# Expert stages with seven-for-eight up-going products over pairs of token tiles

## The diff under test

In the expert stages the up-going products are taken as two by two block products over a pair of token tiles. A matrix (512 by 256: one half of the shared expert's, or one gate or up matrix) and a pair of tiles (512 channels by 2 times 512 tokens) are each cut into blocks, two by two. Instead of eight block products, seven are made, of sums and differences of the blocks; a block product is two multiplications of 128x128 by 128x512. VectorE makes the sums of the weights (four operations of 128x256 a matrix, `weight_sums`) and of the tokens (four of 128x1024 a pair, `token_sums`); one of the latter writes over a part of `xnt`. ScalarE copies the first product out of PSUM (twice for an up matrix, with the two biases), the others gather in three banks, and VectorE adds the parts together (five operations of 128x512 a matrix, `join`). The routing weight now multiplies the gate's silu (`weigh`), and `hide` makes the product with up. The down-going products of the pair's first tile go along with the groups, as before; those of the second tile all follow at the end of the pair, out of a buffer that holds that tile's hidden values of all eight groups. Weights of up and down matrices come from DRAM by rings of 3 and 4, each matrix once a pair. In the delta stage the short jobs that stood ahead of `solve_u` in five of sixteen slots stand behind it, and by the existing rule for slots with a filler there, the third quarter of the long job moves behind `state_step` in those slots.

The diff, cut to its core:

```diff
 HC = FH // P
 SC = D // P
+SG = SC // 2
+GROUPS = SG + NR
+MATS = SG + 2 * NR
+WRING, DRING = 3, 4
 FT = 512
 FN = T // FT
+PAIRS = FN // 2
...
+def matrix(m):
+
+    p, i = divmod(m, MATS)
+    return (p, i, "S") if i < SG else (p, SG + (i - SG) // 2, "GU"[(i - SG) % 2])
+
+
+def ups_before(m):
+    return NR * (m // MATS) + max(m % MATS - SG, 0) // 2
+
+
+def silus_before(m):
+    return 4 * (m - ups_before(m))
+
+
+def down_index(p, side, g):
+    return (2 * p + side) * GROUPS + g
+
+
...
+        ts = sb("token_sums", [P, 3, 2, FT])
         wr = sb("wrouter", [P, KC, NE])
         br = sb("brouter", [P, NE])
...
-        wt = sb("weights_t", [P, T])
-        wb = sb("weights_b", [P, 2, NR, FT])
-        act_g = sb("act_g", [P, 2, FT])
-        hid = sb("hidden", [P, 2, FT])
+        wt = sb("weights_t", [P, FN, P])
+        wb = sb("weights_b", [P, 2, 2, FT])
+        tmp = sb("partial", [P, 4, FT])
+        act_g = sb("act_g", [P, HC, 2, FT])
+        hid_a = sb("hidden_a", [P, 2, HC, FT])
...
+        (w_in, bd_in, wr_in, wt_out, order, logits_ps, logits_out, logits_turned, logits_max, exp_ready, probs_ready, wt_ps,
+         wt_ready, acc_ps, acc_read, stored, product, copied, added, summed, tokens_summed, silued, weighed, hidden,
+         down_done) = (sem(tag + n) for n in names)
+        wd_in = [sem(tag + f"wd_in{n}") for n in range(DRING)]
+        wb_in = [sem(tag + f"wb_in{n}") for n in range(2)]
         wt_dram = nc.dram_tensor(tag + "weights_by_expert", [NT, NE, P], F32).ap()
         x_dram = store_to.rearrange("(n p) d -> n p d", p=P)
+        BA, BB, BC = 0, 1, 2
...
+                def load_mat(m):
+                    if m < PAIRS * MATS:
+                        sp.wait_ge(product, 7 * (m - WRING) + 7)
+                        sp.dma_start(wm[:, m % WRING, 0:4], dram["wmats"][m % MATS]).then_inc(wm_in[m % WRING], 16)
+
+                def load_down(q):
+                    if q < FN * GROUPS:
+                        if q >= DRING:
+                            sp.wait_ge(down_done, q - DRING + 1)
+                        sp.dma_start(wd[:, q % DRING], dram["wdowns"][q % GROUPS]).then_inc(wd_in[q % DRING], 16)
+
...
+                def multiply(m, bank, block, moving, fresh, last_of):
+                    for k in range(2):
+                        ins = pe.matmul(ps[:, bank, :], wm[:, m % WRING, block, k, :], moving[:, k, :],
+                                        start=(fresh and k == 0), stop=(last_of and k == 1), skip_group_check=True)
+                    ins.then_inc(product, 1)
+
+                def products(m):
+                    p, g, kind = matrix(m)
+                    first_of_pair = m % MATS == 0
+                    b11, b21 = xnt[:, 0:2, tokens(p, 0)], xnt[:, 2:4, tokens(p, 0)]
+                    t3, b22 = xnt[:, 0:2, tokens(p, 1)], xnt[:, 2:4, tokens(p, 1)]
+                    pe.wait_ge(wm_in[m % WRING], 16 * (m // WRING + 1))
+                    if m > 0:
+                        if matrix(m - 1)[2] == "U":
+                            pe.wait_ge(hidden, 4 * ups_before(m - 1) + 1)
+                        else:
+                            pe.wait_ge(silued, silus_before(m - 1) + 1)
+                    multiply(m, BA, 0, b11, True, False)
+                    if m > 0:
+                        pe.wait_ge(added, 5 * (m - 1) + 4)
+                    if first_of_pair:
+                        pe.wait_ge(tokens_summed, 4 * p + 2)
+                    pe.wait_ge(summed, 4 * m + 2)
+                    multiply(m, BB, 5, ts[:, 1], True, False)
+                    if m > 0:
+                        pe.wait_ge(added, 5 * (m - 1) + 5)
+                    multiply(m, BC, 4, ts[:, 0], True, False)
+                    if m == 0:
+                        turn_logits()
+                    if first_of_pair:
+                        pe.wait_ge(tokens_summed, 4 * p + 3)
+                    pe.wait_ge(summed, 4 * m + 3)
+                    pe.wait_ge(added, 5 * m + 1)
+                    multiply(m, BB, 2, t3, False, False)
+                    pe.wait_ge(copied, m + 1)
+                    multiply(m, BA, 1, b21, False, True)
+                    if first_of_pair:
+                        pe.wait_ge(tokens_summed, 4 * p + 4)
+                    pe.wait_ge(added, 5 * m + 2)
+                    multiply(m, BB, 3, ts[:, 2], False, True)
+                    pe.wait_ge(summed, 4 * m + 4)
+                    pe.wait_ge(added, 5 * m + 3)
+                    multiply(m, BC, 6, b22, False, True)
+
+                def down(p, side, g):
+                    q, last_mat = down_index(p, side, g), group_mats(p, g)[-1]
+                    pe.wait_ge(wd_in[q % DRING], 16 * (q // DRING + 1))
+                    if g < SG:
+                        pe.wait_ge(silued, silus_before(last_mat) + 3 + side)
+                    else:
+                        pe.wait_ge(hidden, 4 * ups_before(last_mat) + 3 + side)
+                    if q == 0:
                         pe.wait_ge(logits_max, 1)
-                    if v == SC:
-                        pe.wait_ge(wd_in, 16)
+                    for c in range(HC):
+                        hid = (hid_a[:, g % 2, c], hid_b[:, g, c])[side]
+                        for i in range(4):
+                            if g == 0 and c == 0 and q > 0:
+                                pe.wait_ge(acc_read, 4 * (2 * p + side - 1) + i + 1)
...
-                for v in range(1, ALL):
-                    up(v)
-                    if v == SC:
-                        pe.wait_ge(probs_ready, 1)
-                        pe.transpose(ps[:, 3, 0:P], pw[:, :, :].rearrange("p i e -> p (i e)"),
-                                     cst[:, K_ID:K_ID + P]).then_inc(wt_ps, 1)
-                    down(v - 1)
-                down(ALL - 1)
+                products(0)
+                for p in range(PAIRS):
+                    for g in range(1, GROUPS):
+                        for m in group_mats(p, g):
+                            products(m)
+                        down(p, 0, g - 1)
+                        if p == 0 and g == 1:
+                            turn_weights()
+                    down(p, 0, GROUPS - 1)
+                    bias(2 * p)
+                    for g in range(GROUPS):
+                        down(p, 1, g)
+                        if g == 0 and p + 1 < PAIRS:
+                            products(MATS * (p + 1))
+                    bias(2 * p + 1)
 
             @block.scalar
             def _(act):
                 act.wait_ge(logits_ps, 1)
-                act.activation(act_g[:, 0, :], ps[:, 4, :], ACT.Copy).then_inc(logits_out, 1)
+                act.activation(lgt, ps[:, 4, :], ACT.Copy).then_inc(logits_out, 1)
                 act.wait_ge(w_in, 16 * 3)
-                for v in range(ALL):
-                    n, c = units[v % NU]
-                    b = v % 2
-                    if v == 2:
+                for m in range(PAIRS * MATS):
+                    p, g, kind = matrix(m)
+                    act.wait_ge(product, 7 * m + 1)
+                    if m > 0:
+                        act.wait_ge(added, 5 * (m - 1) + 4)
+                    if kind == "U":
+                        c = HC * (g - SG)
+                        act.activation(first_a, ps[:, BA, :], ACT.Identity, bias=bu[:, c:c + 1])
+                        act.activation(first_b, ps[:, BA, :], ACT.Identity, bias=bu[:, c + 1:c + 2]).then_inc(copied, 1)
+                        continue
+                    act.activation(first_a, ps[:, BA, :], ACT.Copy).then_inc(copied, 1)
+                    if m == 1:
                         act.wait_ge(logits_max, 1)
                         act.activation(pw[:, :, :], lg[:, :, :], ACT.Exp).then_inc(exp_ready, 1)
-                    act.wait_ge(up_ps[b], v // 2 + 1)
-                    if n < NR:
-                        if v >= 2:
-                            act.wait_ge(hid_ready[b], v // 2)
-                        act.activation(act_g[:, b, :], ps[:, 2 * b, :], ACT.Silu,
-                                       bias=bg[:, n * HC + c:n * HC + c + 1]).then_inc(gate_ready[b], 1)
-                    else:
-                        if v >= 2:
-                            act.wait_ge(hid_read[b], v // 2)
-                        act.activation(hid[:, b, :], ps[:, 2 * b, :], ACT.Silu,
-                                       bias=bs[:, c:c + 1]).then_inc(hid_ready[b], 1)
+                    table, c0 = (bs, HC * g) if kind == "S" else (bg, HC * (g - SG))
+                    out_a = hid_a[:, g % 2] if kind == "S" else act_g[:, :, 0]
+                    out_b = hid_b[:, g] if kind == "S" else act_g[:, :, 1]
+                    act.wait_ge(product, 7 * m + 5)
+                    if kind == "S" and p > 0:
+                        act.wait_ge(down_done, down_index(p - 1, 0, GROUPS - SG + g) + 1)
+                    if kind == "G":
+                        act.wait_ge(hidden, 4 * ups_before(m))
+                        if m == SG:
```

(214 more changed lines are left out.)

191 lines of the change are left out of this document (75 added, 116 removed).

## What the kernel has to compute

```python
def _L0_ffn_ref(x, ...):          # x normalized, T = 2048, d = 512, n = 6 routed experts, h = 256
    ...
    w = probs[:, :n] * routed_mask              # softmax over 8 gate scores, top 6
    g = jnp.einsum('td,ndh->tnh', xf, Wgate) + bgate
    u = jnp.einsum('td,ndh->tnh', xf, Wup) + bup
    h = jax.nn.silu(g) * u
    eo = jnp.einsum('tnh,nhd->tnd', h, Wdown) + bdown
    routed_out = jnp.einsum('tnd,tn->td', eo, w)
    share = jax.nn.silu(xf @ Ws_up + bs_up) @ Ws_down + bs_down   # Ws_up 512 x 512
    return (routed_out + share).reshape(b, s, d)
...
x = x + attention_a(_layernorm(x))
x = x + ffn(_layernorm(x))
x = x + attention_b(_layernorm(x))      # the delta rule: a scan over tokens, state 128 x 128 a head
x = x + ffn(_layernorm(x))
```

## The kernel as it stood

| what | us |
|---|---|
| measured, median of 3 | 3580.24 |
| the profiled execution's own time | 3582.45 |
| its span in the profile | 3580.5 |
| TensorE (PE) busy | 3398.0 (95%) |
| TensorE weight loads (PEld) busy | 1633.0 (46%) |
| VectorE (DVE) busy | 1885.3 (53%) |
| ScalarE (ACT) busy | 1435.6 (40%) |
| GpSimd (POOL) busy | 125.2 (3%) |

### One profiled run, no edit

The page is one execution under the profiler, slowest core; times in us unless marked ns, Lnnn a source line. Parts: engine busy times, 40 slices in busy tenths (PEclk is TensorE's granted clock), DMA queues, the critical chain, the costliest instruction groups (busy, mean ns, idle before and its releaser), DMA issues. The chain is left out here.

```text
span 3580.5 us, 85211 instructions
## 1 busy us (share of the span) xinstructions
PE 3398.0 (95%) x37232; PEld 1633.0 (46%) x37232; DVE 1885.3 (53%) x3186; ACT 1435.6 (40%) x3321; POOL 125.2 (3%) x457
## 2 busy tenths in 40 slices
PE   7989999996889999999999999999999869999999
PEld 4444444443445444444545454444545434444444
DVE  2321111114787778778877978787888431111111
ACT  2020000003457656766675576567666531000000
POOL 0000000000000000000000000000000000000000
PEclk9999999998989999999999999999999969999999
DMA  4030010004101111121111211111211033000000
GB/s 167 0 99 0 30 30 0 12 0 155 35 29 32 51 54 38 38 67 43 41 52 38 64 35 49 41 38 40 67 40 35 14 133 99 29 1 30 0 12 12
DMA packets 84626, 156.70 MB, mean 44 GB/s; under 512 B 8872, under 2 KB 34856, under 8 KB 80416
## 3 DMA queue, kind: packets, MB, share of 16 engines
q1 hardware_dynamic: 84256, 151.25, 13.1%
HBM read 134.19 MB, written 17.04 MB: 42 GB/s over the span
## 5 line engine op out<-in xcount | busy, mean ns | idle before, releaser
L1384 PE MATMUL psum<-dl_xt,dl_wqkv 128*128 128x512 f32 x1536 | 778.9, 625 | 9.5 <-DVE dl_qkv L1026 9.5
L554 DVE SCALAR_TENSOR_TENSOR f_act_g<-psum,f_bup,f_act_g 128x512 f32<-128x512 f32 x96 | 72.1, 751 | 910.2 <-ACT f_act_g L508 910.2
L1026 DVE SCALAR_TENSOR_TENSOR dl_qkv<-psum,dl_par,dl_qkv 128x511 f32<-128x511 f32 (+2 forms) x576 | 428.6, 744 | 33.4 <-ACT dl_tails L873 26.3
L508 ACT ACTIVATE f_act_g<-psum,f_bgate 128x512 f32<-128x512 f32 x96 | 66.0, 687 | 923.1 <-PE psum L444 923.1
L1384 PEld LDWEIGHTS psum<-dl_xt,dl_wqkv 128*128 128x128 f32 x1536 | 258.2, 190 | 250.3 <-issue 215.1
L444 PE MATMUL psum<-xnt_sb,wup 128*128 128x512 f32 x768 | 345.2, 592 | 0.0
L440 PE MATMUL psum<-xnt_sb,wgate 128*128 128x512 f32 x768 | 345.2, 592 | 0.0
L462 PE MATMUL psum<-f_wdown,f_hidden 128*128 128x512 f32 x768 | 344.9, 592 | 0.0
L1391 PE MATMUL psum<-dl_wo,dl_sg 128*128 128x512 f32 x512 | 260.8, 623 | 1.4 <-issue 1.1
L869 ACT ACTIVATE dl_qkv<-psum,dl_par 128x512 f32<-128x512 f32 x192 | 148.9, 776 | 219.3 <-PE psum L1384 219.2
L444 PEld LDWEIGHTS psum<-xnt_sb,wup 128*128 128x128 f32 x768 | 145.9, 190 | 183.7 <-issue 183.7
(11 more groups left out here) (200 smaller groups left out, 4453.3 us busy)
## 6 DMA issues: line engine op xcount, KB each, us to landing
dl_wqkv<-in_dw_qkv SPq DMA_DIRECT2D x192, 256.0 KB, 2.6
dl_wo<-in_dwo SPq DMA_DIRECT2D x16, 1024.0 KB, 5.2
f_weights_b<-f_weights_by_expert SPq DMA_DIRECT2D x48, 256.0 KB, 6.4
wgate<-in_wgate SPq DMA_DIRECT2D x2, 3072.0 KB, 18.7
wup<-in_wup SPq DMA_DIRECT2D x2, 3072.0 KB, 24.4
f_wdown<-in_wdown SPq DMA_DIRECT2D x2, 3072.0 KB, 11.8
x_sb<-in_x SPq DMA_DIRECT2D x4, 1024.0 KB, 9.1
x_after_experts<-x_sb SPq DMA_DIRECT2D x16, 256.0 KB, 2.2
```

Source lines behind the costliest of these rows:

```text
L1026: tap_ = lambda dl: dve.scalar_tensor_tensor(y_[:, dl:TT], ps[:, bank, 0:TT - dl], par[:, h, 4 * a + 3 - dl:4 * a + 4 - dl], y_[:, dl:TT], ...
L1384: last = pe.matmul(ps[:, bank, :], wq[:, n % RING, m, :], xt[:, u // HG % 2, m, :], start=(m == 0), stop=(m == KC - 1))
```

## Measured

New time over old: 0.9716, so faster.

The kernel after takes 3478.36 us (median of 4 runs, 3476.52 to 3482.49), beside 3580.77 us for the kernel before (4 runs, 3578.93 to 3582.58). The ratio is 0.9716, with a 95% interval of 0.9699 to 0.9732: 102.4 us less by the medians, 96 to 108 us by the interval. The profiled execution of the kernel after took 3482.49 us, the longest of its four, with a span of 3480.7 us.

The account below looks back on a forecast made before the run. The prediction took TensorE to bound the expert stages. From 3580 us it took 101 us for removed multiplications, added 8 us of waits and took 5 us in the delta stage: 3482 us, between 3465 and 3508.

Parts of the forecast that it names:

- TensorE bounds the expert stages: Both expert stages: TensorE is busy for the whole of either window at the full clock, VectorE for 55 of 370 us.
- What a multiplication is worth: Up-going products of both expert stages: 112 fewer multiplications at 0.90 us each, 100.7 us less, all on the path.
- VectorE's added work hides: Expert stages: some 16 us of added VectorE work an expert fits in half of TensorE's 32 us.
- The order leaves room between a product and its next use: Expert stages: one block product (1.8 us) or more in between, against a join of 0.75 us, so few stalls.
- The strongest way to slower: Expert stages: chain product, copy, join, product too long; 56 waits of 2.2 us give back 123 us, 3600 us; slower 0.03.
- 8 us come back at stage starts and pair ends: Expert stages: waits at each stage's first matrix and two pair ends, 3 to 5 us a stage, 8 us in all.
- Delta: 5 us less: Delta stage: five slots cut waits of the solve and next state read (24.5 and 11.8 us), about 5 us less in sum.

## Review

### Why the prediction was right

The main cause: TensorE has 112 fewer multiplications of 128x128 by 128x512 in two stages where it is the only engine that sets the time. With the eighth block product put back, and every sum, join, ring and wait of the change kept, the kernel took 3572.20 us against 3478.36 us, 93.8 us more, and its two expert stages took 1234.1 us, against 1139.4 with seven products and 1231.8 before the change. That leaves it some 8 us below the kernel before (3580.01 us beside it; the ratio's interval allows 5 to 13 us). The delta stage's new order alone, in the kernel before, was worth 8.7 us (3571.20 against 3579.86; 5 to 12 us).

1. **TensorE bounds the expert stages.** Right. In windows of 120 and 200 us of the kernel after it is busy throughout at the full clock, as before.
2. **What a multiplication is worth.** The prediction took 345.2 us of busy time for 384 multiplications, 0.90 us each, and so 101 us in all. That was some 5% too much: the chain of work that ended last shows 56 records of the block products in 24.03 us, so 0.858 us for the two records of a multiplication, and 96 us for 112. A record lasts 592 ns but the next starts after 429 ns, so wherever one group of records gives way to another both count the overlap, and a group's busy time over its count is above the pace. The eighth product put back made the two expert stages 94.8 us longer. It also removed 2.2 us of waits, and the router's records took 1.9 us more in that execution, so the pace calls for 95.8 us and the prediction's price for 100.4; the times alone (93.8 us, some 7 us either way) could not tell the two apart. The Trainium skill, "VectorE: DVE Perf Modes", the section on the TRN2 errata, gives 216 ns for a matmul of 512 columns; the Trainium skill, "FP8 and Floating Point Precision", the section TensorE Precision Notes, gives true FP32 four passes through the array. From these two pages an estimate is four times 216 ns, 0.86 us, and this trace agrees with 0.858.
3. **VectorE's added work hides.** Right in share: it is busy for 58.5 of 120 us where half was said. The estimate of 0.35 us for a weight sum was low; the 224 of them took 0.42 us each. The prediction also left out the sixteen operations of 128x1024 for the token sums, 19.6 us of VectorE in all; no wait of a multiplication is put down to them. The Trainium skill, "VectorE: DVE Perf Modes", the section on the TRN2 errata, has (N + 151) / 0.96 ns for a float32 addition of two tensors, an estimate of 0.42 us for 256 elements and 1.22 us for 1024; this trace agrees, with medians of 424 ns and, for the token sums, 1225 ns.
4. **The order leaves room between a product and its next use.** Right, and the room is now known. With one more VectorE addition of 128x512 ahead of each matrix's first join (the addition that frees the bank of the second product for the fourth) the kernel took 3480.50 us, 2.1 us more. With four, 2.4 us, it took 3588.52 us, 110.2 us more, and all 56 matrices waited, 91.5 us in sum, or 1.6 us each. The room is the 0.83 us between the join's end and the fourth product, as the timeline has it: 2.4 less 0.83 is 1.6.
5. **The strongest way to slower** was that TensorE stands for more than its 1.8 us gain at each matrix, for a time of 3600 us. It did not happen: the waits ahead of the products are 2.2 us over both stages. But with the four more additions it does happen, and the kernel took 3588.52 us. The mechanism is real; the kernel is some 2.4 us of VectorE a matrix away from it.
6. **8 us come back at stage starts and pair ends.** It was 5.6 us: 2.2 us ahead of the products, which is the router's steps of the first matrices (0.57 us in each stage) and, in the first stage, the read-out at the change of pairs with the statistics that follow it there (1.08 us), and 3.4 us, four waits of 0.9 us, where the down-going products follow the bias products directly and wait for their banks to be read. The prediction gave 3 to 5 us a stage; it is 2.8.
7. **Delta: 5 us less.** Right in direction, and probably too small. Put back in the kernel after, the old order cost 11.7 us; the new order alone in the kernel before saved 8.7 us, with 5 to 12 us inside its interval. The wait of the solve for rbuf went from 24.5 to 19.8 us and that of the next read for the state from 11.8 to 7.6 us; whether these waits are the whole of it stays open, as the stage's length differs by several us between executions. The prediction set aside something for new waits of the state's step behind a shorter filler, and none came: that wait was 17.5 us before and is 16.7 us with the new order alone.

So the forecast of 3482 us, 3.6 us above what was measured, rests on three terms that each missed by a few us: 101 for 96, 8 for 5.6 and 5 for about 9. They nearly cancel, which is luck: 96 - 5.6 + 8.7 = 99 us, against 102.4 us measured. The 3 us that are left lie inside the measurement's interval (96 to 108 us), and no cause is shown for them. In the profiled execution the router's own products, which the change doesn't touch, were 2.4 us shorter than before (8.8 against 11.2 us), but with one more addition ahead of each join they took 12.2 us and the kernel 3480.50 us: that part differs from one execution to the next.

### What to carry to other kernels

Where one engine is busy without a gap and another is idle for more than half of the time, arithmetic that trades multiplications for additions pays by the full time of what it removes, if each addition has a free slot between the product that it reads and the product that waits for it. Find the tightest such slot in the timeline (here 0.83 us) and load it with dummy work: one addition more cost 2 us, four undid the gain. Price a removed instruction by the pace of a long run of them in the chain (24.03 us for 56), not by a group's busy time over its count, which was 5% high here.

### What the runs showed of the hardware

- Independent VectorE additions of 128x512 last 0.69 us in the record but follow one another faster: four took 2.50 us, the next join began 2.41 us after the first of them, 0.60 us each. What a chain loses to one more operation is the 0.60, not the 0.69.
- A wait of TensorE costs a little more than its idle time. With four more additions each matrix waited 1.56 us in the steady part of a stage, and two matrices with their down-going products took 34.50 us in place of 30.90, 1.80 us a matrix: 0.24 us on top of the idle time.
- The pace of TensorE did not move with more traffic around it: while VectorE's share of the stage rose from 55 of 370 us to 58.5 of 120, and DMA from 15 to 70 GB/s in the windows shown, a long run of multiplications kept 0.43 us a record (3.44 us from one group of eight to the next before, 24.03 us for 56 after).
